# Results kept as a row on one partition and written in one piece; the end phase in another order, half of its activations on VectorE

**Profile.** How to read it: one execution, slowest core, us unless ns; L and a number is a source line. 1 busy time by engine, 2 the same in 40 slices (tenths; PEclk the granted TensorE clock), 3 DMA queues, 4 the chain that set the end, 5 groups by cost and what they waited for, 6 DMA issues and landing times.

```text
span 462.0 us, 11759 instructions
## 1 busy us (share of the span) xinstructions
PE 397.7 (86%) x3920; PEld 269.1 (58%) x3920; DVE 372.4 (81%) x460; ACT 359.1 (78%) x2748; POOL 242.4 (52%) x262
## 2 busy tenths in 40 slices
PE   0276799898989999899989999999989999899882
PEld 0164445664467666665666666665666667676462
DVE  0145889999987988899888988899897877879940
ACT  1044879979995889879995889879995789958980
POOL 5777777777777777777777775777100000000000
PEclk9998999999989999999989999999999999999997
DMA  5687111111111111112411111113200000000000
GB/s 184 233 312 243 27 29 27 28 28 30 28 29 27 29 27 28 28 31 24 33 26 30 27 28 22 29 29 24 13 3 2 2 0 4 0 2 2 2 1 2
DMA packets 13261, 19.33 MB, mean 42 GB/s; under 512 B 7952, under 2 KB 7952, under 8 KB 12432
## 3 DMA queue, kind: packets, MB, share of 16 engines
q0 software_dynamic: 8192, 8.40, 11.3%
q1 hardware_dynamic: 5008, 10.17, 6.3%
HBM read 18.55 MB, written 0.00 MB: 40 GB/s over the span
## 4 chain that ended last, share of the span: by engine, by line
PE 54%; ACT 17%; DVE 12%; issue 9%; POOL 5%; DMA 2%; DVEq 0%
PE y L350 18%; ACT prod L573 15%; PE y L338 11%; PE acc L370 8%; PE bank L389 7%; DVE prod L546 5%; POOL x L306 5%; DVE prod_t L525 4%; PE bank L397 3%; PE bank L319 3%; DVE h_in L506 3%; PE acc L381 1%; DMA x<-in_tbl_dram,ids_sb 1%; ACT xt L589 1%; DMA ids_sb<-in_ids_dram 1%
## 5 line engine op out<-in xcount | busy, mean ns | idle before, releaser
L573 ACT ACTIVATE prod<-prod 128x64 f32<-128x64 f32 x1328 | 318.3, 243 | 43.3 <-DVE prod L546 40.9
L306 POOL DMA_INDIRECT x<-in_tbl_dram,ids_sb x256 | 241.7, 944 | 82.5 <-issue 77.1
L573 ACT ACTIVATION_READ_ACCUMULATOR prod<-prod 128x1 f32 x1328 | 251.2, 189 | 0.1
L546 DVE TENSOR_TENSOR prod<-y,x 128x1024 f32<-128x1024 f32 (+2 forms) x192 | 175.5, 951 | 47.6 <-PE y L350 35.9
L350 PE MATMUL y<-k_sb,xt 64*128 64x512 f32 (+4 forms) x1024 | 173.0, 461 | 12.3 <-DVE prod L546 5.0
L525 DVE TENSOR_TENSOR prod_t<-y,xt 128x1024 f32<-128x1024 f32 x96 | 116.8, 1217 | 13.6 <-PE y L338 13.4
L338 PEld LDWEIGHTS y<-xt,k_sb 64*128 64x128 f32 x1536 | 99.9, 194 | 43.9 <-issue 18.5
L350 PEld LDWEIGHTS y<-k_sb,xt 64*128 64x128 f32 x1024 | 80.1, 192 | 61.5 <-issue 27.2
L338 PE MATMUL y<-xt,k_sb 64*128 64x128 f32 x1536 | 107.6, 283 | 9.6 <-DVE prod L546 7.2
L506 DVE TENSOR_REDUCE h_in<-prod 128x7 f32<-128x448 f32 (+1 forms) x152 | 94.7, 628 | 0.0
L370 PE MATMUL acc<-prod_t,picks 128*32 128x256 f32 x768 | 47.4, 386 | 0.0
(11 more groups left out here) (33 smaller groups left out, 47.7 us busy)
## 6 DMA issues: line engine op xcount, KB each, us to landing
x<-in_tbl_dram,ids_sb POOLq DMA_INDIRECT x256, 2.5
k_sb<-in_L_rec_kernels_dram SPq DMA_DIRECT2D x2, 1024.0 KB, 5.7
k_sb<-in_L_rec_kernels_dram SPq DMA_DIRECT2D x1, 2048.0 KB, 7.8
k_sb<-in_L_rec_kernels_dram SPq DMA_DIRECT2D x1, 1792.0 KB, 12.4
k_sb<-in_L_rec_kernels_dram SPq DMA_DIRECT2D x1, 1280.0 KB, 8.1
w<-in_W_top_dram SPq DMA_DIRECT2D x1, 1280.0 KB
k_sb<-in_L_rec_kernels_dram SPq DMA_DIRECT2D x1, 512.0 KB, 4.2
w<-in_W_top_dram SPq DMA_DIRECT2D x1, 512.0 KB
```

Of the source, the lines that this page charges most:

```text
L306: nc.gpsimd.indirect_dma_start(x[:, t % X_SLOTS, f * DIM:(f + 1) * DIM], None, tables[f], bass.IndirectOffsetOnAxis(ap=ids_sb[:, t, f:f + ...
L546: done = nc.vector.tensor_tensor(made[:, :, cols], from_y[:, :, cols], both.to_broadcast([128, 2, count * DIM]), ALU.mult)
L573: done = nc.scalar.activation(cols, cols, ACT.Copy, accum_out=h_in[:, t % 2, at:at + 1])
```

**Timings so far.**

| what | before |
|---|---|
| time, median of 3 (lowest to highest) | 463.25 us (463.16 to 463.81) |
| profiled execution: its own time, its span | 463.78 us, 462.0 us |
| mean granted TensorE clock | 0.978 |
| TensorE, VectorE, ScalarE, GpSimd busy | 397.7, 372.4, 359.1, 242.4 us |

**Reference program.**

```python
z = jnp.sum(x, axis=-1)                       # x: 1024 x 32 x 64, gathered
xi = x[:, II, :]                              # II, JJ = triu_indices(32, k=1)
xj = x[:, JJ, :]
outer = jnp.einsum('bpd,pde,bpe->bp', xi, kernels, xj)
h = jnp.concatenate([z, outer, dense_ctx], axis=1)      # 1024 x 544
h = jnp.maximum(h @ W_top1 + b_top1, 0.0)     # 512
h = jnp.maximum(h @ W_top2 + b_top2, 0.0)     # 256
y = h @ W_top3                                # 1024 x 1
```

**Change tried.** The results of two tiles become a row of 256 numbers on partition 0 of y_out: layer 3 has its weight column as the stationary operand and h2_t as the moving one. The store writes that row in one piece, and the last pair of tiles is stored in two halves, each when it is ready. In UNITS the within unit goes from the last place to the fourth from last, and the upright unit (3, 8, 4) takes the last place. In the end phase the first transposes of the sums stand before the first parts of layer 1, ScalarE empties them one unit sooner, the ReLUs of layer 1 and layer 2 alternate between ScalarE and VectorE, and layer 2 takes each part of h1_t as it comes.

```diff
--- before.py
+++ after.py
@@ -56,7 +56,7 @@
          across(14, 4), upright((7, 8, 4)), across(15, 4), upright((4, 5, 3), (6, 7, 1)),
          upright((0, 4, 4)), across(12, 0), upright((1, 4, 4)), upright((2, 4, 4)), across(13, 0),
          upright((3, 4, 4)), upright((0, 8, 4)), across(14, 0), upright((1, 8, 4)), upright((2, 8, 4)),
-         across(15, 0), upright((3, 8, 4)), upright((0, 1, 3), (2, 3, 1)), upright((5, 6, 2), (1, 2, 2)), WITHIN]
+         across(15, 0), WITHIN, upright((0, 1, 3), (2, 3, 1)), upright((5, 6, 2), (1, 2, 2)), upright((3, 8, 4))]
 UPT = len(UNITS)
 ACROSS = [u for u in range(UPT) if UNITS[u][0] == "across"]
 SUMMED = [u for u in range(UPT) if UNITS[u][0] != "across"]
@@ -166,7 +166,7 @@
 
 
 PARTS = [parts_of(t) for t in range(TILES)]
-TAIL = [("turn", 0), ("s2", 1), ("s3", 1)]
+TAIL = [("turn", 0), ("s3", 1)]
 BANK_USES = [("x", 0, 0)] + [part for t in range(TILES) for u in range(UPT) for part in PARTS[t][u]
                              if part[0] not in ("fold", "z")] + TAIL
 
@@ -178,7 +178,7 @@
     X_AXIS = mybir.AxisListType.X
 
     dense_v = dense_ctx.rearrange("(t p) c -> t p c", p=ROWS)
-    out_v = out.rearrange("(m k p) o -> m p (k o)", k=2, p=ROWS)
+    out_v = out.rearrange("(m n) o -> m (n o)", n=2 * ROWS)
 
     ctx = ExitStack()
     with ctx:
@@ -208,7 +208,7 @@
         ids_sb = sb("ids_sb", [128, TILES, FEATURES], i32)
         ident = sb("ident", [128, 128], f32)
         picks = sb("picks", [128, 62], f32)
-        y_out = sb("y_out", [128, 2], f32)
+        y_out = sb("y_out", [1, 2 * ROWS], f32)
 
         y = [ps(f"y{n}", 2 * SIDE_COLS) for n in range(Y_SLOTS)]
         bank, acc = ps("bank", 512), ps("acc", 512)
@@ -216,6 +216,7 @@
         end_y = [y[(TILES * UPT - n) % Y_SLOTS] for n in (3, 2, 1)]
         tail_banks = [acc[:, 0:ROWS], end_y[0][:, 0:ROWS], end_y[0][:, 512:512 + ROWS], end_y[1][:, 0:ROWS]]
         tail_turn = end_y[1][:, 512:512 + ROWS]
+        tail_l2 = [end_y[2][:, 0:ROWS], end_y[2][:, 512:512 + ROWS]]
 
         ident_made = sem("ident_made")
         picks_made = sem("picks_made")
@@ -237,7 +238,8 @@
         turn_filled = sem("turn_filled")
         turn_drained = sem("turn_drained")
         tail_filled = sem("tail_filled")
-        tail_drained = sem("tail_drained")
+        act_cut = sem("act_cut")
+        dve_cut = sem("dve_cut")
         out_done = sem("out_done")
 
         block = ctx.enter_context(nc.Block())
@@ -283,10 +285,13 @@
                 if t >= 3 and t % 2:
                     m = t // 2 - 1
                     sp.wait_ge(bank_drained, filled(("l3", m)))
-                    sp.dma_start(out_v[m], y_out[:, :], allow_slow_non_contiguous=True).then_inc(out_done, 16)
-            sp.wait_ge(bank_drained, filled(("s3", 1)))
-            sp.dma_start(out_v[LAST // 2], y_out[:, :], allow_slow_non_contiguous=True).then_inc(out_done, 16)
-            sp.wait_ge(out_done, 16 * (TILES // 2))
+                    sp.dma_start(out_v[m:m + 1, :], y_out[:, :]).then_inc(out_done, 16)
+            m = LAST // 2
+            for k in range(2):
+                sp.wait_ge(bank_drained, filled(("s3", k)))
+                cols = slice(k * ROWS, (k + 1) * ROWS)
+                sp.dma_start(out_v[m:m + 1, cols], y_out[:, cols]).then_inc(out_done, 16)
+            sp.wait_ge(out_done, 16 * (m + 2))
 
 
         @block.gpsimd
@@ -391,17 +396,18 @@
                                             start=b == 0, stop=b == BLOCKS - 1)
                 return last
 
-            def layer2(dst, k, wide, n):
-
-                for j in range(H1 // 128):
+            def layer2(dst, k, wide, n, js=range(H1 // 128)):
+
+                for j in js:
                     last = nc.tensor.matmul(dst, w2[:, j, n * 128:(n + 1) * 128], h1_t[:, j, k * ROWS:(k + wide) * ROWS],
                                             start=j == 0, stop=j == H1 // 128 - 1)
                 return last
 
-            def layer3(dst, k):
+            def layer3(k, wide):
 
                 for j in range(H2 // 128):
-                    last = nc.tensor.matmul(dst, h2_t[:, j, k * ROWS:(k + 1) * ROWS], w3[:, j:j + 1],
+                    last = nc.tensor.matmul(bank[0:1, 0:wide * ROWS], w3[:, j:j + 1],
+                                            h2_t[:, j, k * ROWS:(k + wide) * ROWS],
                                             start=j == 0, stop=j == H2 // 128 - 1)
                 return last
 
@@ -430,19 +436,16 @@
                 elif kind == "l2":
                     last = layer2(bank[:, 0:2 * ROWS], 0, 2, part[2])
                 elif kind == "l3":
-                    for k in range(2):
-                        last = layer3(bank[:, k:k + 1], k)
+                    last = layer3(0, 2)
                 elif kind == "s1":
                     pe.wait_ge(acc_drained, LAST)
                     for n in range(2):
                         last = layer1(bank[:, n * ROWS:(n + 1) * ROWS], 0, 1, 2 * part[1] + n, range(BLOCKS))
                 elif kind == "s2":
-                    if part[1] == 1:
-                        pe.wait_ge(tail_drained, H1 // 128)
                     for n in range(H2 // 128):
-                        last = layer2(bank[:, n * ROWS:(n + 1) * ROWS], part[1], 1, n)
+                        last = layer2(bank[:, n * ROWS:(n + 1) * ROWS], 0, 1, n)
                 elif kind == "s3":
-                    last = layer3(bank[:, 0:1], part[1])
+                    last = layer3(part[1], 1)
                 else:
                     pe.wait_ge(dve_summed, LAST * SPT + 16)
                     pe.wait_ge(act_summed, LAST * SPT + 16)
@@ -468,12 +471,12 @@
                     make_y(t, u)
 
             units = TILES * UPT
+            use_bank(("turn", 0))
             pe.wait_ge(acc_drained, TILES)
             layer1(tail_banks[0], 1, 1, 0, (0, 1))
             pe.wait_ge(prod_done, units - 2)
             layer1(tail_banks[1], 1, 1, 1, (0, 1))
             layer1(tail_banks[2], 1, 1, 2, (0, 1))
-            use_bank(("turn", 0))
             pe.wait_ge(prod_done, units - 1)
             layer1(tail_banks[3], 1, 1, 3, (0, 1))
             pe.wait_ge(bank_drained, filled(("turn", 0)))
@@ -486,7 +489,17 @@
             pe.wait_ge(turn_drained, 1)
             for n in range(4):
                 layer1(tail_banks[n], 1, 1, n, (4,)).then_inc(tail_filled, 1)
-            use_bank(("s2", 1))
+            pe.wait_ge(prod_done, units)
+            for j in range(4):
+                if j % 2:
+                    pe.wait_ge(dve_cut, j // 2 + 1)
+                else:
+                    pe.wait_ge(act_cut, j // 2 + 1)
+                for n in range(H2 // 128):
+                    last = layer2(tail_l2[n], 1, 1, n, (j,))
+            last.then_inc(tail_filled, 1)
+            pe.wait_ge(act_cut, 3)
+            pe.wait_ge(dve_cut, 3)
             use_bank(("s3", 1))
 
 
@@ -558,6 +571,14 @@
                     waiting = SUMMED.index(u) if u in SUMMED else None
                 sum_unit(t, waiting)
 
+            for n in (1, 3):
+                dve.wait_ge(tail_filled, n + 1)
+                nc.vector.tensor_scalar(h1_t[:, n, ROWS:2 * ROWS], tail_banks[n], bias1[:, n:n + 1], 0.0,
+                                        ALU.add, ALU.max).then_inc(dve_cut, 1)
+            dve.wait_ge(tail_filled, 5)
+            nc.vector.tensor_scalar(h2_t[:, 1, ROWS:2 * ROWS], tail_l2[1], bias2[:, 1:2], 0.0,
+                                    ALU.add, ALU.max).then_inc(dve_cut, 1)
+
 
         @block.scalar
         def _(act):
@@ -601,19 +622,18 @@
                                                 bias=bias2[:, part[2]:part[2] + 1])
                 elif kind == "l3":
                     wait(act, out_done, part[1] * 16)
-                    done = nc.scalar.activation(y_out[:, :], bank[:, 0:2], ACT.Copy)
+                    done = nc.scalar.activation(y_out[:, :], bank[0:1, 0:2 * ROWS], ACT.Copy)
                 elif kind == "s1":
                     for n in range(2):
                         done = relu1(2 * part[1] + n, h1_t[:, 2 * part[1] + n, 0:ROWS], bank[:, n * ROWS:(n + 1) * ROWS])
                 elif kind == "s2":
-                    cols = slice(part[1] * ROWS, (part[1] + 1) * ROWS)
                     for n in range(H2 // 128):
-                        done = nc.scalar.activation(h2_t[:, n, cols], bank[:, n * ROWS:(n + 1) * ROWS], ACT.Relu,
+                        done = nc.scalar.activation(h2_t[:, n, 0:ROWS], bank[:, n * ROWS:(n + 1) * ROWS], ACT.Relu,
                                                     bias=bias2[:, n:n + 1])
                 elif kind == "s3":
                     if part[1] == 0:
                         act.wait_ge(out_done, LAST // 2 * 16)
-                    done = nc.scalar.activation(y_out[:, part[1]:part[1] + 1], bank[:, 0:1], ACT.Copy)
+                    done = nc.scalar.activation(y_out[:, part[1] * ROWS:(part[1] + 1) * ROWS], bank[0:1, 0:ROWS], ACT.Copy)
                 else:
```

(10 more changed lines are left out.)

**Outcome.** Slower: a run takes 0.54% more time than it did.

The kernel became slower: 464.67 us in the median of 8 runs (464.27 to 466.41), against 462.66 us (460.81 to 463.81) for 8 runs of the kernel before. The ratio is 1.0054, with a 95% interval of 1.0034 to 1.0075. The forecast was 456.9 us, with a range up to 461.3 us.

A forecast was written before the change was run, and what follows sets the result against it. It took the end as bounded by the last store, alone under way for 7.9 us. Sum: 463.25 - 4.6 (store) - 0.8 (end phase) - 1.0 (order and layer 3) = 456.85, rounded to 456.9 us, range 454.8 to 461.3 us.

The forecast's parts named there:

- The end of the store: Behind the last engine operation: a 512-byte row replaces 256 4-byte writes, 3.3 us in place of 7.9, minus 4.6 us.
- The end phase: Chain ahead of the last store: layer 2 ends 0.6 us sooner, ReLU pair 0.25 us less, copy longer; minus 0.8 us.
- The order of units: VectorE's 10.7 us wait for the within unit in eight tiles: 0.1 us gained per tile; minus 1.0 us with layer 3.
- The way to the other side: Store completion costs 6.8 us at any size, VectorE waits 0.3 us more per tile: 464.9 us; chance of slower 0.03.

**Why the prediction was wrong.**

The change makes this kernel 0.5% slower (464.67 against 462.66 us) because moving the within unit three places forward in the list of units costs more than the row store and the new end phase give back. With that move alone taken back, the changed kernel took 454.55 us, 10.1 us less; with that move alone made, the kernel before took 471.23 us against 463.01. The larger part is TensorE's granted clock: with matmuls without use put into its longer idle time and the move kept, the changed kernel took 458.00 us, 6.7 us less.

**The end of the store: right cause, size too small.** The prediction took the completion of 256 writes of 4 bytes as the reason for the 7.9 us between the last engine operation and the end, and expected 3.3 us in their place, a gain of 4.6 us; the only duration that it had beside this was a load that landed 2.5 us after its issue. It became 1.5 us, a gain of 6.4 us. The row results and row stores alone, with the old order and the old end phase, showed the same 1.5 us and took 455.13 us against 463.01. The row changes the number of pieces, their size and the partitions that they come from all at once, and halves the last store; which of these counts wasn't tried. The Trainium skill, DMA: Bandwidth & Descriptors, section "Anatomy of one DMA — SWDGE (gpsimd) path", says of DMAs issued from GpSimd that the semaphore is updated only when the last byte is confirmed as landed in the target memory, and gives about 2 us for the fixed part. These stores are issued from SyncE. The traces agree that the time lies behind the last packet (the packets of the old store were all moved by 455.2 us and the span ended at 462.0), and here the whole end with one piece of 512 bytes took 1.5 us, less than that figure.

**The end phase: right at full clock.** The forecast was 0.8 us less for the ReLUs on two engines and the earlier start of layer 2. With the old order of units the stretch from the last transpose of sums to the last operation took 5.09 us, against 5.99 us in the kernel before and 6.09 us with the row store alone, whose copy is 0.1 us longer. In the changed kernel the same stretch ran at a granted clock of 0.73, after TensorE had been idle for 2.26 us (1.39 us with the old order), and took 6.37 us, 1.3 us more than at full clock, so nothing was gained.

**The order of units: this is the step that failed.** The prediction said that TensorE's total is the same, took it that VectorE's wait of 10.7 us for the within unit would shrink, and counted 0.1 us per tile as a gain. The wait ahead of that unit did go to 0.0 us, but it came back ahead of VectorE's other products: its idle time ahead of all of them grew from 71.9 to 77.7 us. At a mean clock of 0.989 it is nearly the same in either order (70.2 us with the old order in the changed kernel, 70.7 us with the new order and TensorE's idle time filled), so that wait had only moved. In place of a gain of 0.8 us in all, the move cost 8 us in the old kernel and 10 us in the changed one. The prediction had put at nothing what the move does to TensorE's own idle times and to its clock:

1. The within unit now stands ahead of the folds and the transposes of the next x, and ScalarE can start its last sums only behind these. In three of the seven tiles this makes the tile longer. They are those that leave TensorE the least idle time (with the old order it was busy for 49.6 of 51.7 us in one, against 46.0 of 49.4 us in a tile that didn't get longer), so it is likely, though not tried, that nothing there could take up the 0.9 us. At full clock with the new order those tiles are 0.8 to 0.9 us longer (52.48 against 51.65 us, 57.83 against 56.96 us; the third likewise), 2.5 us in all. Behind the folds the shorter last unit gives nothing back, since the transposes of the sums then wait for ScalarE.
2. TensorE's idle time ahead of the transposes of the sums, which open each tile, was 0.6 us in six of the seven tiles and 1.3 us in one; it became 1.5 us in all. In four tiles the granted clock fell to 1.2 GHz in or right behind it, three times for long enough to cost 2.2 us and once 0.7 us. Lengths of the four tiles at mixed clock, less those of the same tiles with the idle time filled and the clock full: 54.67 - 52.48, 51.60 - 49.42, 60.07 - 57.83 and 48.17 - 47.49 us make 7.3 us. The kernel before also lost time at this place, 0.9 us in each of two tiles at a granted clock of 0.97 (52.55 us against 51.65 at full clock, and 52.52 against 51.63), so the difference by the clock is 5.5 us.

Together these are 8.0 us. The last tile of the changed kernel started 6.9 us later (403.11 against 396.23 us): the profiled execution of the kernel before spent 1.0 us more than the others in one tile at full clock (50.39 us against 49.42), the one with its first store of 256 pieces, and its first tile of this series began 0.2 us later. With 0.4 us for the tail at the low clock this is the 7.3 us of the last operation, and less 6.4 us for the store it is the 0.8 us by which the spans differ. Against the changed kernel with the old order, whose last operation ended at 451.31 us, the loss is 10.0 us: 2.5 us by the moved work, 6.6 us by the clock in three tiles and 1.3 us by the clock in the tail, less 0.4 us in and ahead of the first tile, where that trace ran at a lower clock too.

That the low clock follows the idle time, and isn't a by-product, is shown by the added matmuls: with 1.1 us of useless work in that idle time the clock stayed at 1.00 in all seven tiles (not in the tail) and the kernel took 458.00 us, 6.7 us less. The Trainium skill, TensorE: Matmul & The Clock Gate, section "What's actually happening", says that a monitor sets the clock by how busy TensorE has been; its section "A second HAM failure mode: psum-queue depth-cycling" tells of a kernel whose short idle times between groups of matmuls made the clock swing. The traces here agree with both: the clock fell with idle times of 1.5 us beside one of 0.95 us, though not in each tile (the same idle time in the other three tiles was followed by full clock). Idle times of 0.6 us at this place were followed by a shorter stretch at 1.2 GHz, in one of the seven tiles in each of the three traces with the old order. What decides between the tiles wasn't tried.

**The way to the other side was named, with the wrong mechanism.** It had VectorE waiting 0.3 us more per tile and a store that takes 6.8 us whatever its size, and came to 464.9 us. That 464.67 us was measured is luck: the store became short, which alone gave 6.4 us back, and the rest of the kernel lost 7.3 us, because TensorE waited for ScalarE and its clock fell.

**What to carry to other kernels.**

Before moving work ahead of a point that another engine waits for, follow that engine's own chain to the next place where it is waited for. An idle time that disappears ahead of one unit (10.7 us here) says nothing by itself: here it came back ahead of other units, and the wait at the start of a tile ended on another engine. Look at the granted clock behind every idle time of TensorE, and price a longer idle time as the idle time plus the stretches at half clock that it may bring; they were the larger part here. A last store of many 4-byte pieces is worth a rearrangement: it held the end for 6.4 us longer than one piece did. And change the order of work in a build of its own: here a gain of 8 us and a loss of 10 us went in together.

**What the runs showed of the hardware.**

- A store of 256 pieces of 4 bytes moved its packets within one slice of 0.2 us, and was complete only some 6.5 us later (SyncE waited for it until 0.4 us before the end of the span). A store of one piece of 512 bytes let the kernel end 1.5 us after the last operation, its issue included.
- While such a store was under way in the middle of the kernel, the packets of a gather took 66.1% and 56.8% of the DMA engines' time over 10 us in two traces; around the row store it was 14.4%.
- Idle times of TensorE of 1.53 us once per tile, with one of 0.95 us and 1.16 us of matmuls just before, went with stretches at 1.2 GHz in four of seven tiles; with 1.09 us of matmuls put into the idle time there were none. Useless work made this kernel 1.4% faster (464.67 to 458.00 us).
- Executions of one kernel differ in time and in clock: the kernel before ran from 461.08 to 465.69 us with a mean granted clock between 0.976 and 0.987. The clock alone doesn't order them (463.29 us at 0.985, 462.55 us at 0.983).
